# A two-batch mixture-of-experts kernel: nearly all blocks as Strassen pairs, and both end phases moved behind them

### What is the reference?

```python
# x: (2, 1024, 256) f32, two batches; each goes through 3 gated MLPs (shared, and 2 of 8 experts)
out = sum over j of gain[b, j] * ((gelu_tanh(x @ gate_j) * (x @ up_j)) @ down_j)   # 256 -> 1024 -> 256
# the second layer: one expert, chosen anew for each batch from its last token
last = out[:, -1, :]
sel = argmax(softmax(gelu(last @ Wp1 + bp1) @ Wp2 + bp2))
h = gelu(out @ W1[sel] + b1[sel])            # 256 -> 512
reasoned = h @ W2[sel] + b2[sel]             # 512 -> 256
result = x + out + 0.3 * (reasoned @ Wo + bo)
```

### What was edited?

Only the first four blocks of batch 0 stay plain. The other 44 are pairs, batch 1's directly behind batch 0's, and both end phases stand behind the last pair. Batch 1's x is loaded in small blocks and transposed by VectorE during batch 0's pairs, where its sums and splits are made too. Batch 0's result, its router and the loading and splitting of its expert's weights are worked off one operation at a time inside batch 1's pairs (`beside`). Several buffers are shared to make room. The diff, cut to its core:

```diff
-    HEAD = (2, 1)
-    TAIL = 2
-    PER_BATCH = 2 * IT * STEPS
+    HEAD = 2
...
-    def paired(j, c, b):
-        return not (j == 0 and c < HEAD[b]) and not (j == STEPS - 1 and c >= CHUNKS - TAIL)
-
...
+    HEAD_TILES = [(i, t) for c in range(HEAD) for t in (1, 0) for i in (2 * c, 2 * c + 1)]
+    PAIRS = [(b, j, i) for b in range(B) for j in range(STEPS) for i in range(IT) if b or j or i >= 2 * HEAD]
+    SWITCH = PAIRS.index((1, 0, 0))
+    units = [(0, 0, i, t) for i, t in HEAD_TILES] + [(b, j, i, None) for b, j, i in PAIRS]
...
+        kept = sb("kept", [P, 4, HALF])
...
+        x1_turned = c32
+        x1_raw = f_raw[:, :].rearrange("p (t k n) -> p t k n", t=2, k=KH)
+        x1_sum = {XT1: x1_raw[:, 1, 0, :], XV2: x1_raw[:, 0, 0, :], XV3: x1_raw[:, 1, 1, :], XV4: x1_raw[:, 0, 1, :]}
...
+        EXPERT_BEHIND = chunk_no(1, 1, 3)
+        NAV, LOGITS = SWITCH + 7, SWITCH + 8
...
+            def load_expert(b):
+                wait_apart(sp, router_dve, 6 * b + 6)
                 if b:
-                    sp.wait_ge(out_ready, 4 * b)
-                wait_apart(sp, router_dve, 6 * b + 6)
+                    for n in range(2):
+                        sp.wait_ge(f_split[n], KH * b)
+                else:
+                    sp.wait_ge(x1_split, 8)
                 k = sp.value_load(rsel[0:1, 0:1], min_val=0, max_val=E - 1)
...
+                if b:
+                    sp.wait_ge(inner_gelu, 2 * FT * b)
                 sp.dma_start(b1_c[:, :], b1[k, :].rearrange("(f p) -> p f", p=P)).then_inc(fb_loaded, 16)
                 for m in range(KH):
                     for g in range(GROUPS):
                         sp.dma_start(f_raw[g * QB:(g + 1) * QB, KH * F + m * F:KH * F + (m + 1) * F]
                                      .rearrange("j (r i) -> j r i", i=QB),
                                      in_blocks(W2[k, :, :], m, g)).then_inc(f_loaded[1], 16)
+                if b:
+                    sp.wait_ge(b2o_done, KH * b)
                 sp.dma_start(b2_row[:, :], b2[k, :].partition_broadcast(P)).then_inc(b2_loaded, 16)
+
...
+                        if C == CHUNKS:
+                            for t, k2 in X1_ORDER:
+                                for g in range(GROUPS):
+                                    sp.dma_start(x1_raw[g * QB:(g + 1) * QB, t, k2, :]
+                                                 .rearrange("j (r i) -> j r i", i=QB),
+                                                 in_blocks(x[1, t * HALF:(t + 1) * HALF, :], k2, g)
+                                                 ).then_inc(xq_loaded, 16)
+                            load_x(1, 1)
+                            load_x(1, 0)
+                        if C == EXPERT_BEHIND:
+                            load_expert(0)
+            load_expert(1)
+            for b in range(B):
...
+            def beside(n):
+
+                k = n - 9
+                if k in (0, 2, 4, 6):
+                    x1_hi(k)
+                    x1_hi(k + 1)
+                k = n - SWITCH
+                if k == 1:
+                    copy_c(0, 0)
+                if k in (3, 5):
+                    t = (5 - k) // 2
+                    round_c(0, t, 0)
+                    round_c(0, t, 1)
+                if n == NAV:
+                    sc.wait_ge(router_loaded, 64)
+                    load_table(ACT.Gelu, 0)
+                    router_gelu(0, turn[:, BANK_A[(n + 1) % 2], 0:1])
+                    load_table(ACT.Gelu_apprx_tanh, 1)
+                if n == LOGITS + 1:
+                    load_table(ACT.Exp, 2)
+                    router_exp(0)
+                    load_table(ACT.Gelu_apprx_tanh, 3)
+                if k in (13, 15):
+                    round_f(0, k - 13)
+                    round_f(0, k - 12)
+                if k in (17, 19):
+                    bias_c(0, (19 - k) // 2)
...
...
+                if n == SWITCH + 1:
+                    copy_c(0, 1)
                 sc.wait_ge(m_done[2], n + 1)
                 gelu((b, j, i), 0, turn[:, BANK_B, :])
-                for C, piece in between:
-                    hi(C, piece)
+                prepare(chunk_no(b, j, i // 2) + 1, i % 2)
+                beside(n)
...
+            def x1_turn(n):
+                t, k = X1_ORDER[n]
+                ve.wait_ge(xq_loaded, 16 * GROUPS * 4)
+                ve.wait_ge(xs_split, 4)
+                ve.transpose(x1_turned[:, t, k, :], x1_raw[:, t, k, :]).then_inc(x1_turned_done, 1)
+
...
+            def beside(n):
+
+                k = n - 2
+                if k in (0, 1, 3, 5):
+                    x1_turn((0, 1, None, 2, None, 3)[k])
+                elif k in (2, 4, 6, 7):
+                    x1_sums((2, 4, 6, 7).index(k))
+                elif 8 <= k < 16:
+                    x1_lo(k - 8)
+                k = n - SWITCH
+                if k == 1:
+                    take_moe(0, 0)
+                if 4 <= k < 8:
+                    rest_moe(0, (7 - k) // 2, k % 2)
+                if k == 10:
+                    router_choice(0)
+                if k == 11:
+                    turn_wo()
+                if k in (13, 14):
+                    turn_w2(0, k - 13)
+                if k in (15, 16):
+                    bias(0, k - 15)
+                if 17 <= k < 21:
+                    rest_f(0, k - 17)
+
+            def pair(b, j, i, before):
+
+                C = chunk_no(b, j, i // 2) + 1
                 n = pair_no[b, j, i]
                 if before:
                     up0_product(*before)
                     h_rest(*before, 1)
-                piece_work(slots[0])
+                prepare(C, i % 2, 0)
+                if n == SWITCH + 1:
+                    take_moe(0, 1)
                 if before:
                     h_rest(*before, 0)
-                piece_work(slots[1])
+                prepare(C, i % 2, 1)
+                beside(n)
                 ve.wait_ge(m_done[7], n + 1)
                 ve.wait_ge(e_saved, n + 1)
                 ve.tensor_tensor(up1, turn[:, BANK_A[n % 2], :], e_kept, ALU.add).then_inc(up1_done, 1)
@@ -668,54 +829,67 @@
                 if n:
                     ve.wait_ge(gelu_done, gelu_no[b, j, i, 0])
                 ve.tensor_tensor(gate1, turn[:, BANK_D, :], b_kept, ALU.add).then_inc(gate1_done, 1)
-                piece_work(slots[2])
+                prepare(C, i % 2, 2)
+                if n == LOGITS:
+                    router_logits(0, turn[0:1, BANK_A[(n + 1) % 2], 0:E])
                 ve.wait_ge(up1_done, n + 1)
                 h_product((b, j, i), 1, up1)
...
+                if n == SWITCH:
+                    pe.wait_ge(x1_split, 8)
+                if n == NAV + 1:
+                    pe.wait_ge(nav_gelu, 1)
+                if n == LOGITS + 1:
+                    pe.wait_ge(router_dve, 1)
                 product(A, [w_term(C, G0, i, 0)], True, True).then_inc(m_done[1], 1)
...
+                if n in (NAV, LOGITS):
+                    other = BANK_A[(n + 1) % 2]
+                    pe.wait_ge(h_done, h1)
+                    if n == NAV:
+                        router_hidden(0, turn[:, other, 0:1])
+                    else:
+                        router_out(0, turn[0:1, other, 0:E])
                 pe.wait_ge(b_saved, n + 1)
...
+            turn_x(1)
+            turn_x(0)
+            waiting = []
+            for n, (i, t) in enumerate(HEAD_TILES):
+                if n in (0, 2):
+                    pe.wait_ge(x_split, KH * (n // 2 + 1))
+                tile(i, t)
+                if n == 2:
+                    pe.wait_ge(x_summed, 4)
+                    clear(1)
+                    clear(0)
+                waiting.append((0, 0, i, t))
+                if 2 <= n < len(HEAD_TILES) - 1:
+                    down(waiting.pop(0))
+            for b, j, i in PAIRS:
+                pair(b, j, i, waiting[:2])
+                waiting = waiting[2:] + [(b, j, i, 1), (b, j, i, 0)]
+
+            down(waiting[0])
+            inner(0, 0, 0)
+            down(waiting[1])
+            inner(0, 0, 1)
+            down(waiting[2])
+            inner(0, 0, 2)
+            inner(0, 0, 3)
+            router_hidden(1, acc[:, 1, 0, 0:1])
+            inner(0, 1, 0)
+            router_out(1, acc[0:1, 1, 1, 0:E])
+            inner(0, 1, 1)
             for b in range(B):
...
-                j = STEPS - 1
-                for n, (i, t) in enumerate(TAIL_TILES):
-                    tile_gate(b, j, i, t, lambda: router_hidden(b) if n == 5 else None)
-                    if n == 5:
-                        pe.wait_ge(nav_gelu, b + 1)
-                        pe.matmul(acc[0:1, 1, 1, 0:E], nav[:, :], wp2[:, :], start=True, stop=True,
-                                  skip_group_check=True).then_inc(rlogit_done, 1)
-                    tile_up(b, j, i, t)
-                    waiting.append((b, j, i, t))
-                    for _ in range((2, 1, 1, 1, 2, 0, 1, 3)[n]):
-                        down(waiting.pop(0))
-                assert not waiting
```

(248 more changed lines are left out.)

557 lines of the change are left out of this document (190 added, 367 removed).

### What did one profiled run look like?

The page is one execution under the profiler, slowest core; times in us unless marked ns, Lnnn a source line. Parts: engine busy times, 40 slices in busy tenths (PEclk is TensorE's granted clock), DMA queues, the critical chain, the costliest instruction groups (busy, mean ns, idle before and its releaser), DMA issues.

```text
span 440.9 us, 6360 instructions
## 1 busy us (share of the span) xinstructions
PE 434.0 (98%) x2054; PEld 360.6 (82%) x2054; DVE 333.2 (76%) x564; ACT 275.1 (62%) x478; POOL 11.6 (3%) x22
## 2 busy tenths in 40 slices
PE   6999999999999999999999999999999999999996
PEld 3888888888888888788987888888888888878896
DVE  4887878788888664569987888888888867445882
ACT  5547676768676743666656686767767766347540
POOL 3700000000000000000000000000000000000000
PEclk9999999999999999999999999999999999999999
DMA  7612202111121431050060111211121110004002
GB/s 250 168 29 67 73 25 64 56 52 46 48 73 48 148 90 25 2 107 1 24 186 30 52 45 49 71 48 50 48 73 46 50 49 0 1 0 97 13 3 93
DMA packets 34896, 26.51 MB, mean 60 GB/s; under 512 B 11344, under 2 KB 34128, under 8 KB 34864
## 3 DMA queue, kind: packets, MB, share of 16 engines
q1 hardware_dynamic: 34208, 25.44, 20.0%
q0 software_dynamic: 512, 0.66, 0.6%
q10 hardware_dynamic: 144, 0.01, 0.0%
HBM read 24.00 MB, written 2.10 MB: 59 GB/s over the span
## 4 chain that ended last, share of the span: by engine, by line
PE 96%; DMA 1%; ACT 1%; DVE 1%; SPq 0%; issue 0%; DVEq 0%
PE turn L925 64%; PE acc L925 30%; DMA xo<-in_x_dram 1%; PE acc L1045 1%; PE acc L1080 1%; ACT L508 1%; DVE h L631 0%; ACT h_hi L430 0%; PE acc L1022 0%; ACT c L510 0%; DVE xo L869 0%; SPq L310 0%; SPq L316 0%; ACT table_seed L508 0%; PE acc L1126 0%
## 5 line engine op out<-in xcount | busy, mean ns | idle before, releaser
L925 PE MATMUL turn<-xT_hi,w_lo 128*128 128x512 f32 x350 | 137.1, 392 | 0.0
L925 PE MATMUL turn<-xT_lo,w_hi 128*128 128x512 f32 x350 | 136.3, 389 | 0.0
L925 PE MATMUL turn<-xT_hi,w_hi 128*128 128x512 f32 x350 | 136.2, 389 | 0.0
L430 ACT ACTIVATE h_hi<-h 128x512 fp32r<-128x512 f32 x96 | 60.4, 629 | 56.2 <-DVE h L631 56.2
L641 DVE TENSOR_TENSOR h_lo<-h,h_hi 128x512 fp32r<-128x512 f32 x96 | 66.5, 694 | 21.8 <-ACT h_hi L430 19.7
L925 PEld LDWEIGHTS turn<-xT_hi,w_lo 128*128 128x128 f32 x350 | 65.7, 188 | 14.5 <-ACT turn L439 0.7
L925 PEld LDWEIGHTS turn<-xT_hi,w_hi 128*128 128x128 f32 x350 | 65.7, 188 | 13.8
L925 PEld LDWEIGHTS turn<-xT_lo,w_hi 128*128 128x128 f32 x350 | 65.7, 188 | 13.3
L925 PE MATMUL acc<-h_hi,w_lo 128*128 128x512 f32 x192 | 74.9, 390 | 0.0
L925 PE MATMUL acc<-h_lo,w_hi 128*128 128x512 f32 x192 | 74.7, 389 | 0.0
L925 PE MATMUL acc<-h_hi,w_hi 128*128 128x512 f32 x192 | 74.7, 389 | 0.0
(11 more groups left out here) (134 smaller groups left out, 464.3 us busy)
## 6 DMA issues: line engine op xcount, KB each, us to landing
w_raw<-n_L_cond_skill_gate_dram SPq DMA_DIRECT2D x16, 256.0 KB, 2.9
w_raw<-in_L_cond_skill_up_dram SPq DMA_DIRECT2D x16, 256.0 KB, 2.7
w_raw<-n_L_cond_skill_down_dram SPq DMA_DIRECT2D x16, 256.0 KB, 2.7
xo<-in_x_dram SPq DMA_DIRECT2D x4, 512.0 KB, 5.0
w_raw<-_L_cond_shared_gate_dram SPq DMA_DIRECT2D x8, 256.0 KB, 4.2
w_raw<-in_L_cond_shared_up_dram SPq DMA_DIRECT2D x8, 256.0 KB, 4.2
w_raw<-_L_cond_shared_down_dram SPq DMA_DIRECT2D x8, 256.0 KB, 4.1
out_dram<-xo SPq DMA_DIRECT2D x8, 256.0 KB, 2.2
```

The source lines that it names most:

```text
L430: sc.activation(h_hi[:, m % RING, :], h32[:, m % 2, :], ACT.Copy).then_inc(h_hi_done, 1)
L925: ins = pe.matmul(o, l, r, start=start and i == 0, stop=stop and i == len(passes) - 1, skip_group_check=True)
```

### How long did it take before?

| | |
|---|---|
| time, median of 3 | 443.56 us |
| profiled execution, its time | 442.74 us |
| its span | 440.9 us |
| PE busy | 434.0 us (98%), 2054 instructions |
| VectorE (DVE) busy | 333.2 us (76%), 564 instructions |
| ScalarE (ACT) busy | 275.1 us (62%), 478 instructions |
| GpSimd (POOL) busy | 11.6 us (3%) |
| chain that ended last | PE 96%; DMA 1%; ACT 1%; DVE 1% |
| granted TensorE clock | 1.0 |

### What was predicted before the run?

TensorE's matmul chain was taken to set the time: 443.56 - 6.8 (matmuls) - 1.8 (transposes) + 0.9 (added stalls) = 435.9 us, range 434.0 to 439.5.

### Faster or slower?

Run time went down by 1.7%.

The changed kernel takes 436.36 us (median of 4 runs, 435.39 to 436.69) against 443.69 us before (median of 4 runs, 443.52 to 446.38): the ratio is 0.9833, with a 95% interval of 0.9809 to 0.9857. The profiled executions took 436.26 and 442.74 us, with spans of 434.5 and 440.9 us.

What follows compares the result with a forecast made beforehand.

Steps and rivals of the forecast that it cites:

- TensorE sets the time: In ordinary pairs TensorE's 512-column matmuls start 0.227 us apart without a gap; its waits total 3.5 us, nearly all at the start.
- Thirty matmuls fewer, 6.8 us: Gate and up: ten plain blocks of 24 matmuls become pairs of 21, saving 30 x 0.227 = 6.8 us on TensorE.
- Sixteen transposes off TensorE, 1.8 us: The 16 transposes of batch 1's input leave TensorE, what follows each eight starting 0.8 to 0.9 us behind: about 1.8 us saved.
- VectorE's extra operation per pair is hidden: Before the sum making up1, 0.62 us idle takes a 0.69 us operation; nine queued matmuls (2.0 us) hide the 0.1 us slip.
- The rival of the prediction: Busy VectorE can't take the extra work; 36 pairs stretch by 0.3 us each, giving 445.8 us; chance of slower 0.04.
- The router's table loads, "perhaps 0.3 us of stall twice": On ScalarE in the odd pairs, the router's 1.28 us table loads fit badly, stalling perhaps 0.3 us twice.
- The second expert's W2 comes about 2 us late and is nearly all hidden: Between the end phases, W2 may come 2 us late; queued matmuls hide all but 0.3 us.

### Why was the prediction right?

The prediction was 435.9 us, with 434.0 to 439.5 as its range; measured were 436.36 us. The main cause of the gain is that 30 matmuls fewer run on an engine that hardly ever waits: 6.8 of the 7.3 us. Not every step of the prediction was right, and that it came within 0.5 us is partly luck: two errors of about 1 us each cancelled.

**TensorE sets the time: right.** Matmuls of 512 columns start 0.227 us apart in the pairs of both kernels, and TensorE was busy for 98% of both spans. When, in the changed kernel, 30 such matmuls were computed a second time, with no work added to another engine, the kernel went from 436.33 to 443.12 us: 6.8 us, or 0.226 us each.

**Thirty matmuls fewer, 6.8 us: right.** The three passes of gate and up stand at 350 matmuls each before and 340 after. With the count put back the kernel was within 0.7 us of the kernel before.

**Sixteen transposes off TensorE, 1.8 us: right.** With sixteen more transposes in the end phase of the changed kernel, those of batch 0's result done twice, they cost 1.76 us in the timeline and took it from 436.33 to 437.99 us. VectorE makes up for the ones of x with four transposes of 128x512, 0.70 us each; the pairs in which they lie kept their 7.48 us.

**VectorE's extra operation per pair is hidden: right, but not for the reason given.** The prediction let the sum that makes up1 slip by 0.1 us and had nine queued matmuls (2.0 us) hide it. In a full odd pair VectorE's last free stretch before that sum went from 0.62 us to at most 0.1, the sum did not slip (4.68 us behind the h product, 4.69 before), and the pair kept its 7.48 us. Nor are the nine matmuls the room that counts. With one further operation of VectorE in every pair the kernel took 442.14 us, and the pairs that already had one grew to 7.62 and 7.76 us, although up1 was still ready 1.9 us before it was needed. A late sum reaches TensorE by another way: the second sum behind it, ScalarE's gelu, VectorE's h product, ScalarE's rounding of h, and then the seed of the next pair (the copy of its first product), for which TensorE waits. In the changed kernel the seed was ready 0.53 us early. So VectorE had 0.3 to 0.5 us left per pair, not the 18% (1.3 us) that its busy share of 82% suggests. The rival of the prediction, pairs stretched by VectorE, was one operation away.

**The router's table loads, "perhaps 0.3 us of stall twice": the term that was mis-sized.** They cost 0.70 and 1.32 us, 2.0 us instead of 0.6. In the first of the two pairs ScalarE has 1.8 us between the end of its last weight operation (246.43) and the end of the sum for its next gelu (248.26). Two loads of 1.28 us, two one-column activations and the router's own take 3.1 us (246.43 to 249.52). The gelu therefore starts about 1.2 us later than it could, the next pair's seed as well, and with the 0.53 us by which a seed is early 0.7 us are left. In the second pair the gelu starts about 1.85 us later than it could (266.35 against 264.48), and 1.3 us are left. Most of the difference does not come from ScalarE: in the first pair TensorE itself had lost 0.45 us to the router's small matmuls (0.68 us from their start at 245.54 to the second product behind them, where 0.227 us are the rule), which put the sum off by as much; another 0.13 us come from the exponential and the reading of its sum, which take longer than the one-column gelu. With the tanh gelu in place of the exact gelu and of the exponential, so without these loads, both stalls vanished from the trace and the kernel took 434.19 us. So about 2 us of what the change could bring were given back here. The Trainium skill ("ScalarE: Activation LUTs", section "What ACT_TABLE_LOAD costs") states about 1283 ns for a load and about 1380 ns of drain on top for every switch. The trace agrees on the load (1.28 us). It shows no such drain: the load at 263.14 begins 0.02 us after the activation before it ends, and the next activation begins 0.02 us behind it. The measurement decides, and a switch costs 1.3 us here.

**The second expert's W2 comes about 2 us late and is nearly all hidden: right, and more than nearly.** VectorE waited 2.20 us for it before its transpose at 399.06, and TensorE went on without a gap; of the 0.3 us that were charged for it nothing came.

**What the sum left out.** From its fourth 512-column product to its last matmul TensorE took 427.4 us before (9.87 to 437.30) and 420.0 us after (10.82 to 430.82), 7.4 us less. The matmuls are 6.8 and the transposes 1.8 of these, and the stalls gave 2.0 back, so 0.9 us remain that the prediction had at nothing. They are small gaps. About half are starts that come some 0.1 us late behind a group of small matmuls or a wait, of which there are fewer now. The other half are groups that ran slowly at the old places: eight transposes of batch 0's result took 1.04 and 0.87 us and take 0.79 us now, and the router's four small matmuls took 0.44 us and take 0.36 us. Why these starts come late no run shows. The spans are then accounted for: -7.4 us, +0.95 us for the slower start of the profiled execution of the changed kernel (last section) and +0.1 us behind the last matmul are -6.4 us, and 434.5 - 440.9 = -6.4 us. The prediction had added 0.9 us for the table loads and W2, and they cost 2.0 us; it came near since these missing 1.1 us met a gain of 0.9 us that it had not counted.

### What carries over to other kernels?

When the limiting engine runs without a gap, the gain of a change is the count of its instructions times their distance, and that can be taken from two rows; what has to be judged with care is whether each other engine still has room inside one period of the loop, in the order in which it works. Take that room from the idle times between the rows of one period, not from the busy share of the span: here 82% busy meant 0.3 to 0.5 us free of 7.48. Work that comes once, such as a table load, wants a place with room for its whole duration: two switches and what they frame need 3.1 us, and ScalarE offered 1.8 and 1.4 us in the two pairs, and 0.5 us by which the seed is early. And look for every way by which a late operation reaches the limiting engine: the nearest use of its result had 2 us of room here, the way through the next pair's seed 0.5 us.

### What was not expected of the hardware?

The start of the kernel varies from one execution to the next. In the profiled execution of the changed kernel the granted clock was at its lower level (1.2 GHz) from 7.3 to 10.7 us of the span. TensorE had been idle for 1.4 us before its first transposes of x and for another 1.0 us between the two groups of them, both times behind the loading of x. The first products then came 0.57 and 0.43 us apart in place of 0.227:

```profile
7.89 1.97 PE L1236 MATMUL acc<-ident,xo 128*128 128x128 f32 x8 [1.03 <-DMA xo<-in_x_dram]
9.51 0.78 PE L1054 MATMUL turn<-xT_hi,w_lo 128*128 128x512 f32 x1
10.08 0.63 PE L1054 MATMUL turn<-xT_lo,w_hi 128*128 128x512 f32 x1
10.51 0.48 PE L1054 MATMUL turn<-xT_hi,w_hi 128*128 128x512 f32 x1
10.82 0.40 PE L1054 MATMUL turn<-xT_hi,w_lo 128*128 128x512 f32 x1
```

The profiled execution of before had none of this, with idle times of 1.1 and 1.0 us at the same places. These idle times alone don't decide it: the changed kernel with one more operation of VectorE per pair had 1.0 and 1.1 us and did fall to the lower level. Of the six profiled executions of the changed kernel and its edits five had it, all but the one without table loads in batch 0's router. The kernel before has no second profile, but other executions of it had mean clocks of 0.995 too, the value of the profiled execution of the changed kernel. So the change does not seem to be the cause, though where in those executions the clock was low is not on record. The lower clock explains the 0.95 us by which TensorE's fourth product starts later than in the kernel before (10.82 against 9.87). It is not all that varies: the kernel before, run beside the experiments, took 443.4 to 445.9 us in executions with a mean clock of 1.0. That is why a stall of 1 us in such a kernel is better read from the traces than from two medians.
